# Constant products on TensorE behind each bucket of the last generation, and eighty while the last placing writes run

## The edit

GpSimd raises the semaphore `l3_split` once more, ahead of the last four placing writes. TensorE waits for it behind the second generation and then runs 80 products of 256 columns into `bank[7]`; in the last generation it runs two such products between each bucket's sums and the network's step. Nothing reads their result.

```diff
@@ GpSimd, the placing writes
                     for k in range(SB_K if n < NSB else REST_DMAS):
                         parts = REST_TAIL if n == NSB and k == REST_K else P
+                        if n == NSB and k == REST_DMAS - 4:
+                            pool.sem_inc(s("l3_split"), 1)
                         pool.indirect_dma_start(l3_sorted, ...)
@@ TensorE
             with pe.If(flag2):
+                def keep_warm(n):
+
+                    for _ in range(n):
+                        pe.matmul(bank[7][:, 0:2 * P], ones16[:], io256[:], start=True, stop=True)
+
                 def node_sums(gen, n):
...
                 for n in range((GENS - 1) * NBK):
                     node_sums(n // NBK, n)
+                pe.wait_ge(s("l3_split"), NSB + 2 - EARLY)
+                keep_warm(80)
                 for t in range(NBK):
                     node_sums(GENS - 1, (GENS - 1) * NBK + t)
+                    keep_warm(2)
                     b = t // BT - 1
                     if b >= 0:
                         (mlp_turn, mlp_first, mlp_second, mlp_third)[t % BT](b)
```

## The program it belongs to

```python
def _L3_gnn_ref(x, edge_index, edge_attr, u, batch, W1, b1, W2, b2, W3, b3):
    seg = edge_index[0]
    sums = segment_sum(edge_attr, seg, num_segments=n)      # 200,000 x 48
    cnt = segment_sum(ones, seg, num_segments=n)
    v_e = sums / maximum(cnt, 1.0)[:, None]
    comb = concatenate([x, v_e, u[batch]], axis=1)
    h = relu(comb @ W1 + b1)
    h = relu(h @ W2 + b2)
    return h @ W3 + b3
...
h = maximum(layernorm(x), 0.0)
x = x + _L3_gnn_ref(h, edge_index, edge_attr_48, ...)
```

## Baseline

| what | value |
|---|---|
| time, median of 3 (lowest to highest) | 4293.2 us (4284.37 to 4298.82) |
| profiled execution: its own time, its span | 4296.52 us, 4294.8 us |
| mean granted TensorE clock over the span | 0.827 of full speed |
| TensorE (matmul) busy | 2870.4 us, 67% |
| VectorE busy | 2770.4 us, 65% |
| ScalarE busy | 1514.7 us, 35% |
| GpSimd busy | 3077.9 us, 72% |
| GpSimd placing writes, share of the chain that ended last | 32% |

### Its profile

One profiled execution on the slowest core, in us unless ns is written; L12 is line 12 of the kernel. 1 busy time (PEld: TensorE's weight loads), 2 busy tenths in 40 slices (PEclk: granted clock), 3 DMA queues, 4 the chain that ended last, 5 costly groups with the idle time before them and its releaser, 6 DMA issues.

```text
span 4294.8 us, 78563 instructions
## 1 busy us (share of the span) xinstructions
PE 2870.4 (67%) x18300; PEld 1679.0 (39%) x18301; DVE 2770.4 (65%) x9841; ACT 1514.7 (35%) x3742; POOL 3077.9 (72%) x3186
## 2 busy tenths in 40 slices
PE   6477777777777777777717694485768559434457
PEld 2244444444444444444403342242334334234334
DVE  6799898998998989889853311513332232476586
ACT  4244444444444444344421221132122222178701
POOL 2577777777777777777777777777777777777760
PEclk9799899998999999889858896795888759767756
DMA  8544444444444444444327694491677518556452
GB/s 255 181 103 108 112 102 106 108 107 105 108 105 108 102 107 112 101 105 108 79 72 276 239 328 163 152 331 51 221 262 277 206 51 298 181 174 214 163 144 71
DMA packets 675892, 665.50 MB, mean 155 GB/s; under 512 B 527973, under 2 KB 549843, under 8 KB 675763
## 3 DMA queue, kind: packets, MB, share of 16 engines
q1 hardware_dynamic: 358419, 476.35, 33.9%
q0 software_dynamic: 100064, 110.65, 12.0%
q10 hardware_dynamic: 217280, 77.10, 7.1%
HBM read 465.01 MB, written 195.49 MB: 154 GB/s over the span
## 4 chain that ended last, share of the span: by engine, by line
POOL 34%; issue 11%; PE 2%; DVE 2%; ACT 1%; DMA 0%; POOLq 0%; DVEq 0%; ACTq 0%; SPq 0%
POOL l_sorted L737 32%; POOL l_sorted L719 1%; PE bank L1998 1%; PE bank L2095 1%; PE bank L2089 0%; PE bank L2103 0%; DVE hid_T L1726 0%; ACT arena L997 0%; ACT arena L991 0%; POOL ld_all L711 0%; DVE arena L1700 0%; ACT bank L860 0%; PE bank L2055 0%; ACT arena L861 0%; DVE work L1316 0%
## 5 line engine op out<-in xcount | busy, mean ns | idle before, releaser
L711 POOL DMA_INDIRECT ld_all<-rel_table,rel_and_z x1564 | 1493.3, 955 | 504.1 <-issue 406.6
L737 POOL DMA_INDIRECT l_sorted<-arena,l_pos x1499 | 1487.7, 992 | 461.3 <-issue 456.3
L1910 PE MATMUL bank<-hid_T 128*128 128x400 f16 x2346 | 847.4, 361 | 504.4 <-DVE arena L1431 436.0
L1911 PE MATMUL bank<-hid_T 128*128 128x384 f16 x2346 | 830.4, 354 | 0.0
L1422 DVE TENSOR_SCALAR hid_T<-count_key,hid_T 128x400 f16<-128x400 int16 x2346 | 634.8, 337 | 18.5 <-PE bank L1915 12.0
L804 ACT CAST ld_all<-bank 128x400 fp8e4<-128x400 f32 x391 | 192.4, 492 | 1123.0 <-DMA adjacency<-ld_all 860.7
L1910 PEld LDWEIGHTS bank<-hid_T 128*128 x2346 | 239.1, 102 | 741.0 <-issue 585.5
L1998 PE MATMUL bank<-ld_all 128*128 128x512 fp8e4 (+1 forms) x1950 | 427.4, 378 | 76.1 <-DVEq L1334 73.8
L1915 PE MATMUL bank<-ld_all,arena 128*32 x4692 | 430.3, 234 | 0.1
L1998 PE MATMUL bank<-rel_and_z,ld_all 128*128 128x512 fp8e4 (+1 forms) x1872 | 394.3, 367 | 1.6 <-DMA rel_and_z<-adjacency 1.5
L1915 PEld LDWEIGHTS bank<-ld_all,arena 128*32 128x32 f32 x4692 | 321.2, 113 | 173.0 <-issue 128.4
(11 more groups left out here) (314 smaller groups left out, 4260.1 us busy)
## 6 DMA issues: line engine op xcount, KB each, us to landing
ld_all<-adjacency SPq DMA_DIRECT2D x144, 832.0 KB, 6.3
rel_and_z<-adjacency SPq DMA_DIRECT2D x144, 832.0 KB
l_sorted<-zeros SPq DMA_DIRECT2D x156, 424.0 KB
arena<-in_edge_attr SPq DMA_DIRECT2D x195, 256.0 KB
adjacency<-ld_all ACTq DMA_DIRECT2D x391, 104.0 KB
ld_all<-l_sorted SPq DMA_DIRECT2D x33, 949.0 KB, 5.8
ld_all<-rel_table,rel_and_z POOLq DMA_INDIRECT x1564
l_sorted<-arena,l_pos POOLq DMA_INDIRECT x1517
```

What stands on the lines that cost most here:

```text
L711: pool.indirect_dma_start(ring[:, c % RING, 0:TW], None, rel_table, bass.IndirectOffsetOnAxis(ap=rel_i[:, c:c + 1], axis=0)).then_inc(s(f" ...
L737: pool.indirect_dma_start(l3_sorted, bass.IndirectOffsetOnAxis(ap=l3_pos[0:parts, n * SB_K + k:n * SB_K + k + 1], axis=0), rows16[q][0:par ...
L1910: pe.matmul(b0[:, 0:w0], low[:, 0:P], pair_hot[q % 2][:, k, 0:w0], start=k == 0, stop=k == CG - 1)
L1911: pe.matmul(b1[:, 0:GW - w0], low[:, P:2 * P], pair_hot[q % 2][:, k, 0:GW - w0], start=k == 0, stop=k == CG - 1)
```

## Measured

The edit hardly moved the run time (-0.44%).

| | before | after |
|---|---|---|
| time, median (lowest to highest), 5 runs each | 4291.19 us (4281.34 to 4298.82) | 4274.66 us (4269.67 to 4275.39) |
| ratio, with its 95% interval | | 0.9956 (0.9938 to 0.9974) |
| profiled execution: time, span | 4296.52, 4294.8 us | 4274.16, 4272.4 us |
| mean granted clock | 0.827 | 0.837 |
| last placing write starts | 4170.53 | 4169.24 |

The kernel is 16.5 us faster by the medians. The kernel before is now timed five times, so its median is 4291.19 us and no longer the 4293.2 us that the forecast starts from. Lines behind the first insertion moved by two (the first layer is L2091, was L2089), behind the second by seven.

What follows compares the result with a forecast made beforehand. The prediction took TensorE's chain of waits, paced by its granted clock, to bound the last generation: 4293.2 - 16.6 (clock held) + 2.6 (pairs) + 1.6 (eighty late) = 4280.8, say 4280 us, between 4270 and 4292.

Steps and rivals of the forecast that it cites:

- the batches' length is the clock's: Last generation: ten batches cost 1.60 us more each than the 7.22 us pace, 16.0 us in all, because the clock fell.
- four fifths of the 20.7 us of loss come back, 16.6 us: Last generation: denser TensorE work holds the clock; fully held it gives 20.7 us, of which 16.6 us is counted.
- a busy share of 0.74: TensorE's busy share in the last generation, at which the clock once stayed and once fell; reason for counting four fifths.
- the forecast had put 2.8: Steps behind 4280.92, at the end of the last generation: 2.8 us to regain if the clock is fully held.
- one pair of each batch's four lies on the chain, 2.6 us in all: Last generation: three pairs per batch lie in TensorE's waits, one on the chain; 12 times 0.22, 2.6 us added.
- the eighty end 1.6 us late: Ahead of the last generation's first sums: eighty products, first 3 us or so at half clock, end 1.6 us late.
- The way to slower: Last generation: clock unmoved, eighty 8.9 us late, batches 11 us longer in twelve; about 4313 us; slower by over 0.3%: 0.12.
- the 4.2 us of cost: Last generation: what the change adds, 2.6 us for pairs on the chain and 1.6 us for the eighty ending late.

## Review

### Why the prediction came out right, and which of its terms were off

The change adds products that nobody reads to TensorE in the last generation of the edge sums, 120 us at the end of the program. There TensorE sums the rows of 49 buckets and, behind each bucket, runs one step of a small network, four steps to a batch of four buckets. The change puts eighty products ahead of this stretch, while GpSimd's last placing writes run, and a pair of products behind each bucket. It was forecast at 4280 us, from 4293.2; the medians are 4274.66 and 4291.19 us, a ratio of 0.9956 with an interval of 0.9938 to 0.9974.

**The main cause** is TensorE's granted clock. Two products of 256 columns behind each bucket keep it at 1.00 (2.4 GHz) where before it fell to 0.50 (1.2 GHz) for long stretches. With these pairs alone the kernel took 0.9956 of the time before, all of the gain; with the eighty products alone 0.9995; with both, measured again, 0.9957. From the last placing write to the end the profiled executions took 124.3 us before, 103.2 us with the change, 102.9 us with the pairs alone and 127.1 us with the eighty alone. The mere presence of more instructions does not do it: with pairs of 16 columns in the same places the kernel took 0.9973 and, measured again, 0.9995 of the time before, and its batches took 7.22 us at full clock and 9.98 at half, as with no pair.

**That the batches' length is the clock's: right.** A batch of four buckets takes 7.22 us at full clock and 9.98 at half, in every trace, with pairs, without them, and with pairs of 16 columns. The Trainium skill, "TensorE: Matmul & The Clock Gate", "What's actually happening", says that the throttled state is the default and activity releases it. The traces agree for the start of the generation: the clock was 0.50 before the first sums and rose behind them without any warm-up, after about 8 us with the pairs alone and after about 13 us in the kernel before.

**That four fifths of the 20.7 us of loss come back, 16.6 us: too low for the profiled executions.** There all of it did, and 0.3 us more. The reason given, that at a busy share of 0.74 the clock once stayed and once fell, was not what happened: with the pairs TensorE was busy for 16.2 us of 20 and the clock, once it had risen in the first batch, held to the last pair in all three traces that have them throughout. The 0.74 was itself a mixed reading, from a window of which 3.7 us were at half clock; at full clock it was 13.86 of 20. The spans differ by 22.4 us: 16.15 in the ten batches from the second (88.15 to 72.00), 1.67 in the one before, 3.20 in the steps behind the last whole batch's first layer (13.88 to 10.68, where the forecast had put 2.8), 0.09 ahead of the first layer, and 1.29 because the last placing write fell earlier. No run ties this last term to the change: that write moved by 11.9 us between the eight profiled executions, to either side of the kernel before. The steps behind the last pair are not held reliably: in a second trace of the changed kernel the clock fell there, and they took 2.3 us more.

**That one pair of each batch's four lies on the chain, 2.6 us in all: wrong, it is 0.** Pairs run for the first 24 buckets only showed it inside one trace: first layers 7.21 us apart with and without, and TensorE's wait ahead of them 0.50 us instead of 0.72. The pair ahead of the transposes does delay them by 0.22 us, but VectorE comes to their result later still. An engine's program order is not yet its critical path.

**That the eighty end 1.6 us late: not in the first trace, nearly so in the second.** Their length was forecast well, 10.4 us of which some 3 at half clock, and they took 10.40. But they ended 1.27 us before the first sums, as they were started 2.8 us ahead of the record of the write that their signal precedes; in the other trace TensorE came to them later, and the first sums were 1.4 us late. Little comes back for it. In the kernel with the eighty alone the clock they had raised to 1.00 fell again while TensorE waited 3.08 us for the first sums. In the second trace of the changed kernel no such wait followed them and the clock stayed up, which gave back 0.7 us of the 1.4.

**The way to slower,** that denser work does not move the clock, did not happen: the first layers took 1.14 us in every batch from the second on.

**How much of the match is luck:** the forecast had a gain of 12.4 us (16.6 back, 4.2 paid), and the medians show 16.5, later 18.6 on another chip. That 16.5 lies so near the 16.6 is partly luck, since the 16.6 stood for a clock held in part and the 4.2 us of cost were not paid. The pairs held the clock fully, and the kernel before took 5.3 us less by its median than in the execution that the forecast was read from.

**Why the medians show less than the traces:** the profiled execution of the kernel before, 4296.52 us, lay 5.3 us above its median, 4291.19, and that of the changed kernel, 4274.16 us, 0.5 below its own. The kernel before spread over 17.5 us in five runs, the changed one over 5.7; later, on another chip, over 29.8 us in 19 runs and 14.8 in ten. How long the clock happened to stay up may be part of this, and so may where the last placing write fell; no run separates the two, as only the profiled executions show their clock by stretch.

**Open:** whether products of 16 columns hold the clock a little (0.9973, then 0.9995), and how few columns would do.

### What to carry to other kernels

Where TensorE's steps are on the chain with short waits between them, compare the same step's duration along the stretch: 1.14 us here and 2.09 there is the clock, and filling the waits with products that nobody reads can give it back for nothing, as long as each fits in a wait that something else ends. Put the filler where the work is thin, all along. Products ahead of the stretch gained nothing here by themselves: one wait of 3.08 us behind them lost the clock that they had raised. Test the two parts alone before keeping both.

### What the runs showed of the hardware that was not expected

- The clock fell without a long wait. In the kernel before TensorE's waits in the batches were at most 0.72 us, and the clock still went from 1.00 to 0.50 near 4216.3, after about 27 us at 13.86 us of 20 busy. With the pairs, at 16.2 of 20, it held for over 70 us.
- In the kernel before TensorE was then busy for 17.88 of 20 us at half clock, and the clock did not rise for some 40 us, though it had risen about 13 us behind the first sums of the same generation. At half clock the same work takes longer, so the busy share in microseconds did not tell here when it would rise. With the pairs alone it rose in about 8 us.
- With the eighty alone the clock fell within one wait of 3.08 us. Without that wait, with the pairs behind, it stayed at 1.00 through a window in which TensorE was busy for only 1.93 us of 4. In the first trace of the changed kernel, with a wait of 1.27 us behind the eighty, it fell at about 4176 although the pairs ran.
- A semaphore that GpSimd raises between two indirect writes had let TensorE go on by 4162.63, while the write behind it is recorded at 4165.42. So the raise took effect ahead of the record of a write that stands behind it in the program; the traces do not show why.
